# Six-phase conversions of the past inputs split into one phase per step on ScalarE

**Profiler page.** How to read it: one execution, slowest core, us unless ns; L and a number is a source line. 1 busy time by engine, 2 the same in 40 slices (tenths; PEclk the granted TensorE clock), 3 DMA queues, 4 the chain that set the end, 5 groups by cost and what they waited for, 6 DMA issues and landing times.

```text
span 236.7 us, 13069 instructions; the slowest of 8 cores (235.1 to 236.7 us)
## 1 busy us (share of the span) xinstructions
PE 216.9 (92%) x5852; PEld 205.2 (87%) x5852; DVE 184.5 (78%) x418; ACT 152.4 (64%) x370; POOL 32.5 (14%) x47
## 2 busy tenths in 40 slices
PE   2399899999789998999999999999999999889894
PEld 1178787899788997899899999999999999889893
DVE  1386689588788896889767886998868977888886
ACT  3376878467869868876757664675547556476641
POOL 0000000022222222243100000000013331133110
PEclk9999999999999999999999999999999999999999
DMA  5899998000000000000000000000000000200010
GB/s 111 257 351 313 337 316 289 14 3 3 3 3 6 3 7 3 4 6 3 6 3 6 4 3 6 3 6 3 6 4 4 6 3 6 93 6 3 3 73 22
DMA packets 5529, 13.57 MB, mean 57 GB/s; under 512 B 608, under 2 KB 3808, under 8 KB 4704
## 3 DMA queue, kind: packets, MB, share of 16 engines
q1 hardware_dynamic: 5184, 12.70, 16.7%
q10 hardware_dynamic: 288, 0.01, 0.1%
HBM read 11.66 MB, written 1.05 MB: 54 GB/s over the span
## 4 chain that ended last, share of the span: by engine, by line
PE 69%; DVE 9%; DMA 8%; ACT 7%; issue 4%; SPq 4%; DVEq 0%; ACTq 0%
PE own_bank L961 36%; PE past_bank L961 26%; DMA ring<-x_past_in 8%; PE spare L961 2%; ACT past_hi L499 2%; PE spare L1071 2%; PE spare L1077 2%; PE spare L1074 2%; DVE peaks L676 1%; DVE h_hi L714 1%; DVE taken L708 1%; ACT cand L443 1%; SPq L370 1%; SPq L381 1%; ACT w_store L432 1%
## 5 line engine op out<-in xcount | busy, mean ns | idle before, releaser
L961 PE MATMUL own_bank<-h_hi,w_store 128*128 128x65 f16 x1392 | 51.2, 193 | 4.4 <-DVE h_hi L745 2.4
L961 PEld LDWEIGHTS own_bank<-h_hi,w_store 128*128 128x128 f16 x1392 | 46.2, 97 | 5.9 <-issue 5.7
L961 PE MATMUL past_bank<-past_hi,w_store 128*128 128x64 f16 (+2 forms) x1008 | 46.1, 200 | 0.6 <-issue 0.6
L961 PEld LDWEIGHTS past_bank<-past_hi,w_store 128*128 128x128 f16 x1008 | 39.7, 98 | 0.8 <-issue 0.8
L486 ACT ACTIVATE own_bank<-x_sums 128x260 f32<-128x260 f32 x84 | 32.3, 391 | 4.4 <-DVE x_sums L637 2.4
L961 PE MATMUL past_bank<-past_h,w_store 128*128 128x64 f16 x912 | 34.3, 194 | 0.4
L961 PEld LDWEIGHTS past_bank<-past_h,w_store 128*128 128x128 f16 x912 | 30.3, 98 | 1.0 <-issue 0.5
L961 PE MATMUL own_bank<-rh_hi,w_store 128*128 128x65 f16 x688 | 25.4, 193 | 1.6 <-DVE rh_hi L692 1.4
L961 PEld LDWEIGHTS own_bank<-rh_hi,w_store 128*128 128x128 f16 x688 | 23.0, 97 | 2.4 <-issue 2.1
L443 ACT ACTIVATE cand<-own_bank 128x260 f32<-128x260 f32 x28 | 10.7, 384 | 18.3 <-PE own_bank L961 18.3
L708 DVE SCALAR_TENSOR_TENSOR taken<-cand,z_gate 128x260 f32<-128x260 f32 x28 | 12.0, 429 | 13.2 <-ACT cand L443 12.4
(11 more groups left out here) (100 smaller groups left out, 377.7 us busy)
## 6 DMA issues: line engine op xcount, KB each, us to landing
ring<-w_in SPq DMA_DIRECT2D x6, 1024.0 KB, 14.6
ring<-x_past_in SPq DMA_DIRECT2D x4, 780.0 KB, 10.9
ring<-w_in SPq DMA_DIRECT2D x4, 256.0 KB, 8.3
x_own<-x_own_in SPq DMA_DIRECT2D x2, 272.0 KB, 6.4
x_own<-x_own_in SPq DMA_DIRECT2D x1, 544.0 KB, 9.8
out<-y SPq DMA_DIRECT2D x1, 512.0 KB, 3.4
out<-y SPq DMA_DIRECT2D x1, 384.0 KB, 3.2
out<-y SPq DMA_DIRECT2D x1, 128.0 KB, 1.7
```

Source lines behind the costliest of these rows:

```text
L961: return nc.tensor.matmul(dst, weights, v, start=False, stop=True, skip_group_check=True)
```

**Old kernel.**

| what | before |
|---|---|
| median time of 3 runs | 239.84 us |
| time of the profiled execution | 238.6 us |
| its span, slowest core | 236.7 us |
| spans of the 8 cores | 235.1 to 236.7 us |
| PE busy | 216.9 us (92%) |
| DVE busy | 184.5 us (78%) |
| ACT busy | 152.4 us (64%) |
| granted TensorE clock, mean of a core | 0.996 to 1.000 |
| `past_hi` conversions of six phases, 128x1560 | 4, median 1522 ns |
| ScalarE copies of 128x260 (L486) | 84, mean 391 ns |

**Computes.**

```python
def step(h, inp):
    x_t, prop = inp
    comb = jnp.concatenate([x_t, h], axis=-1)
    z = jax.nn.sigmoid(comb @ Wz + bz)
    r = jax.nn.sigmoid(comb @ Wr + br)
    comb2 = jnp.concatenate([x_t, r * h], axis=-1)
    h_cand = jnp.tanh(comb2 @ Wh + bh)
    h_new = (1.0 - z) * h + z * h_cand
    h_next = jnp.where(prop, jnp.tanh(h_new @ Wp + bp), h_new)
    return (h_next, h_new)
```

**Patch.** The first piece of six phases stays whole. For steps 4 to 21, ScalarE converts phase n + 2 between the past r gate and the past z gate of step n; the three conversions at the ends of steps 3, 8 and 14 are gone. Those who wait for converted phases (TensorE's `fill`, VectorE's peak, the reuse of a ring slot) count phases in place of pieces. The peak of the last past piece goes from step 21 to step 22, and the peak of a weight piece that was sought at step 22 goes to step 21.

```diff
-PAST_PEAKS = [17, 18, 19, 21]
+PAST_PEAKS = [17, 18, 19, 22]
-PAST_SPLIT_AT = {3: 1, 8: 2, 14: 3}
+SPLIT_AHEAD = 2
...
+        def past_highs_to(phase):
+
+            return max(phase - PAST_FOLD + 2, 1)
...
-            def split_past(n):
-
-                i = arrival("past", n)
+            def split_past(first, phases):
+
+                i = arrival("past", first // PAST_FOLD)
+                into = first % PAST_FOLD
                 act.wait_ge(loaded[i], 16)
-                nc.scalar.activation(past_hi[:, n * PAST_FOLD:(n + 1) * PAST_FOLD], staged(i), ACT.Copy, scale=X_SCALE).then_inc(past_hi_ready, 1)
+                nc.scalar.activation(past_hi[:, first:first + phases], staged(i)[:, into:into + phases], ACT.Copy, scale=X_SCALE).then_inc(past_hi_ready, 1)
...
-            split_past(0)
+            split_past(0, PAST_FOLD)
...
                 past_gate(R, past_r, ACT.Sigmoid, n)
+                if PAST_FOLD <= n + SPLIT_AHEAD < PAST_LEN:
+                    split_past(n + SPLIT_AHEAD, 1)
                 past_gate(Z, past_z, ACT.Sigmoid, n)
...
-                if n in PAST_SPLIT_AT:
-                    split_past(PAST_SPLIT_AT[n])
...
-                    dve.wait_ge(past_hi_ready, PAST_PARTS)
+                    dve.wait_ge(past_hi_ready, past_highs_to((PAST_PEAKS.index(n) + 1) * PAST_FOLD - 1))
...
-                pe.wait_ge(past_hi_ready, (phase + (pair_place(n, g) == 0)) // PAST_FOLD + 1)
+                pe.wait_ge(past_hi_ready, past_highs_to(phase + (pair_place(n, g) == 0)))
```

More of the change, by code:

```diff
@@ L105 @@
 PEAK_STEPS = [1, 2, 3, 4, PASS_FULL_FROM] + list(range(PASS_FULL_FROM + 1, LAST))
-PAST_PEAKS = [17, 18, 19, 21]
+PAST_PEAKS = [17, 18, 19, 22]
 assert len(PEAK_STEPS) == PEAKS - 1 and len(PAST_PEAKS) == PAST_PIECES
-PAST_SPLIT_AT = {3: 1, 8: 2, 14: 3}
+SPLIT_AHEAD = 2
+assert PAST_FOLD > SPLIT_AHEAD
 OWN_SEAMS = OWN - 1
@@ L378, in _ @@
                     else:
-                        sp.wait_ge(past_hi_ready, m + 1)
+                        sp.wait_ge(past_hi_ready, past_highs_to((m + 1) * PAST_FOLD - 1))
                 src = w_in[:, n] if kind == "w" else x_past_in[:, n * PAST_FOLD:(n + 1) * PAST_FOLD]
```

**Predicted.** TensorE was taken to bound the loop, idling only where a gate comes late. From 239.84 us, 2.2 off for two waits and 0.6 back for copies gave 238.2 us, range 237.3 to 239.3.

**Outcome.** Faster: a run takes 0.65% less time than it did.

The changed kernel takes 238.36 us (median of 4 runs, 238.03 to 238.85) against 239.92 us before (4 runs): a ratio of 0.9935, 95% interval 0.9913 to 0.9956. That is 1.56 us less, with an interval of 1.06 to 2.09 us. Timed again on another chip, beside fresh runs of the kernel before, it had a ratio of 0.9945 (0.9924 to 0.9966); one of its ten runs took 249.9 us, with two cores at a granted clock of 0.88, and the ratio is taken without it.

What follows compares the result with a forecast made beforehand.

Steps and rivals of the forecast that it cites:

- The wait at the end of step 3: TensorE's 1.24 us wait for rh_hi, with the conversion ahead of step 4's r gate, was expected to go.
- The wait at the end of step 8: TensorE's 0.94 us wait, with the conversion ahead of the tanh layer, was expected to go.
- The piece of step 14: Conversion at the end of step 14: lies under the longer full-accuracy products, so removing it gives nothing.
- The copies in ordinary steps: ScalarE copies of about 0.38 us each, held by about 0.56 us of waiting ahead of past z.
- the give-back: Copies in steps 5, 9 and 13 delay ScalarE's next gates; 0.2 us each reaches TensorE, 0.6 us back; later steps have room.
- The swap of the peaks: Swapped VectorE peaks of steps 21 and 22: put at nothing.
- The strongest way to the other side: Copies delay past z or the next r gate in all 18 steps by some 0.15 us, 2.7 us; time 240.3 us.

Runs made afterwards that it cites:

- second profile: The changed kernel once more, as it is: 237.63 us against 238.89 for the kernel before, ratio 0.9945 (0.9924 to 0.9966).
- that without any conversion: The kernel before with its three whole pieces moved ahead of step 1, so steps 1 to 28 have no conversion: 239.80 us against 238.89, ratio 1.0038.

**Why the prediction was right, and where it was not.**

The prediction was 238.2 us, 1.6 us less; measured were 238.36 us and 1.56 us less.

The main cause is the one it named first. A 1.52 us conversion stood in ScalarE's queue at the end of step 3, ahead of the next step's r gate, and TensorE waited for the product behind that gate. With that piece taken away the distance from step 3 to step 4 (from one start of `taken`, the product of candidate and z gate on VectorE, to the next; medians over the eight cores here and below) fell from 6.59 to 5.18 us, and on every core by as much. With it put back alone in the changed kernel, the wait of 1.24 us returned and the kernel took 239.59 us against 239.72 before: nothing was left of the gain that could be measured.

The Trainium skill, "PSUM — Partial Sum Buffer", section "Engine vs sequencer instructions", says that the queues of ScalarE and VectorE are strictly first in, first out. The trace agrees: with the piece back, the r gate started at 65.06 us, 1.41 us behind the start of the conversion and directly behind it.

Point by point:

- The wait at the end of step 3 was put at 1.24 us, read from TensorE's idle time. It was worth 1.40 us. The idle time did not go altogether (0.34 us is left, for VectorE, which is busy with a peak), so that 0.90 us came from it. The other 0.49 us came from the candidate gate of the same step, which before had run late behind the conversion as well: it started 1.32 us behind the start of its matmuls, and now 0.83. The measured 1.40 us came from two parts of which the prediction knew one.
- The wait at the end of step 8 was put at 0.94 us. That was too much. On the best core 8 to 9 fell by 0.9 us, but the median fell by 0.61 and, over 8 to 10, by 0.37 (0.57 in the second profile). Two things took the rest: TensorE stopped by itself for about 0.3 to 0.6 us in the same place on most cores in the first profile and on half of them in the second, for no releaser that the profile names (called holds below), and the next step was 0.23 us longer. With this piece alone put back the kernel took 238.85 us against 239.72, where the other piece alone took the whole gain, so that it is clearly the smaller of the two.
- The piece of step 14 was said to give nothing. Right: 14 to 15 is 8.05 us with it and 8.04 without.
- The copies in ordinary steps were said to lie in ScalarE's idle time ahead of past z. Right for the ordinary steps from 6 to 12: in step 8, 0.24 us of the 0.56 was left after the copy. In step 4 only 0.31 us was idle, and past z came 0.22 us later, but 4 to 5 stayed at 6.63 us. With the copies moved behind past z, out of that idle time, the lowest 8 to 9 of the eight cores is 6.47 us against 6.21, and 11 to 12 is 4.63 us against 4.51.
- The step that failed is the give-back: it was put at 0.2 us in each of steps 5, 9 and 13, and nothing from step 14 on. In step 5 it is 0.1 us: the lowest 5 to 6 of the eight cores is 4.59 us with a copy there and 4.48 to 4.50 in all four kernels without one; the rest of what the medians show there is TensorE's own holds, since some core has 4.95 us or more in every kernel. The copy moved past z by only 0.12 us there. In step 9 it is about 0.1 us as well: with a copy in step 9 and the whole piece of step 8 back, the lowest 9 to 10 is 4.74 us, against 4.64 in the kernel before. In step 13 it is nothing (7.30 and 7.31 us), although past z came 0.30 us later. It comes instead in steps 16 and 20, 0.30 us each, where the prediction saw only that ScalarE had room. ScalarE had, but there is no idle time directly ahead of past z in these steps, and VectorE's program order made past z matter: first the kept product, then a peak of 1.21 us, then the tanh state that TensorE already waited 0.28 us for. Steps 14 and 18, where past z moved by the same 0.31 us and no tanh layer follows, did not get longer. With the copies behind past z both steps were back at 9.94 and 9.65 us.
- The swap of the peaks was put at nothing. Alone it took 0.22 us off step 21, because the long peak (1.77 us against 1.21) had stood on VectorE ahead of `rh_hi`, the product of reset gate and state that TensorE takes next.

The terms as measured, in us: -1.40 (step 3), -0.37 (steps 8 and 9), +0.1 (step 5), +0.31 and +0.30 (steps 16 and 20), -0.22 (the swap): together -1.28, inside the measured interval of 1.06 to 2.09 less. The two profiles of the changed kernel have 0.83 and 1.46 us less over steps 1 to 28; they differ by TensorE's holds. So the forecast total came out close partly because errors of both signs met: too much for step 8 and for steps 9 and 13, too little for step 3, steps 16 and 20, and the swap.

The strongest way to the other side, that the copies delay past z or the next r gate by 0.15 us in all 18 steps, did not come: of the 18 copies those of steps 16 and 20 cost 0.3 us each and those of steps 5 and 9 about 0.1; for the others no cost stands out from the holds.

**What to carry to other kernels.**

A long side job in an in-order queue costs by what stands right behind it, not by its length: of three equal conversions of 1.52 us one was worth 1.40 us, one 0.4 to 0.6 and one nothing. Cut into pieces, such a job should go where the engine idles, and "this engine has room" is not enough: follow the very next instruction behind the piece to its readers on other engines, and the program order of those, up to the engine that bounds. Where an engine's idle time is read as a gain, look for what else of the same step ran late behind the same cause, and for which engine is the next to be late.

**What was not expected of the hardware.**

TensorE stops by itself for 0.15 to 0.67 us, mostly in steps 4 to 10 and now and then in step 12 or 22 to 24, without a releaser in the profile, in all of these kernels, on some cores and not on others; on one core they fall in other steps in the next profile. The step distances come in levels: 5 to 6 is about 4.5, 4.7 or 4.96 us in the kernel before as in that without any conversion. From step 14 on, where a step has more matmuls, the median distances that the edits don't touch agree to 0.01 us, but for one of 0.03, over all eight profiles. A hold inside the tanh layer behind step 8 (0.26 to 0.58 us, some 4 us behind `taken`) stands on several cores in each profile of the changed kernel, and on none in the three kernels in which TensorE waits 0.9 us for the tanh state there. The wait may have covered it; no run here shows whether it did, or whether the earlier start brings the hold about.

What these holds are was not settled. The Trainium skill, "Runtime: NRT & Kernel Launch", section "Instruction fetch mechanics", says that an engine fetches its instructions by DMA in blocks while it runs and that crossing a block is mostly hidden; the page of the profile lists 48 packets of an instruction queue for both kernels, but no run here shows that a hold is such a crossing.
